# Gathering experts' rows into buffers and adding them on VectorE and GpSimd, in place of transfers that add

### What does this kernel compute?

```python
x = x + attention_0(layernorm(x), ctx)          # 16 heads of 16 channels, 512 columns, rotary
x = x + moe(layernorm(x))                        # 64 experts, 6 for each row of 512
    # eo = down(silu(gate(gx)) * up(gx)) * weight
    # routed = zeros.at[buf_tok].add(eo); out = routed + shared
x = x + attention_1(layernorm(x), ctx)           # the same shape, no rotary
x = x + ffn(layernorm(x))
```

### Which lines change?

From batch 3 on, a round of gathers goes into one of two pairs of new buffers (got) with no add in the transfer. At the same steps VectorE adds the round before to tile 0 of the batch and GpSimd adds it to tile 1; a round's last add, of choice 5, falls in step 1 of the next batch. Batch 2 is collected as before. The moments of batch b + 2 begin at step 2 in place of 1. A few semaphores are merged, among them those of layer one's loads of x.

```diff
+        self.got_in = [[ctx.enter_context(nc.semaphore(f"got_in{p}{t}")) for t in range(CT)] for p in range(2)]
+
+        self.got_added = [self.rows_added, ctx.enter_context(nc.semaphore("got_added"))]
+        self.added_before = [2 * CT * TOP, 0]
 
...
+    def number(self, b, k):
+
+        return TOP * (b - 3) + k
+
+    def gather_on_pool(self, pool, got, b, k):
+        r = self.number(b, k)
+        for t in range(CT):
+            if r >= 2:
+                pool.wait_ge(self.got_added[t], self.added_before[t] + r - 1)
+            pool.sem_inc(self.mem["passed"], 1)
+            pool.indirect_dma_start(out=got[r % 2][t][:], out_offset=None, in_=self.mem["expert_rows"],
+                                    in_offset=self.offset(CT * b + t, k)).then_inc(self.got_in[r % 2][t], 16)
+
+    def add(self, engine, got, b, k, t):
+        r = self.number(b, k)
+        engine.wait_ge(self.got_in[r % 2][t], 16 * (r // 2 + 1))
+        if r >= 1:
+            engine.wait_ge(self.got_added[t], self.added_before[t] + r)
+        X = self.X[:, CT * b + t, :]
+        engine.sem_inc(self.mem["passed"], 1)
+        engine.tensor_tensor(X, X, got[r % 2][t][:], ALU.add).then_inc(self.got_added[t], 1)
+
...
     def stats_on_vector(self, dve, b, t):
-        dve.wait_ge(self.rows_in[b % 2][t], 16 * TOP * (b // 2 + 1))
+        if b < 3:
+            dve.wait_ge(self.rows_in[b % 2][t], 16 * TOP * (b // 2 + 1))
+        else:
+            dve.wait_ge(self.got_added[t], self.added_before[t] + TOP * (b - 2))
...
+            got = [[sb(f"got{p}{t}", [128, N], F32) for t in range(CT)] for p in range(2)]
...
+        def next_round(engine, b, k, t):
+
+            if b < B and t == 1:
+                rows.gather_on_pool(engine, got, b, k)
+            if k > 0 and b < B:
+                rows.add(engine, got, b, k - 1, t)
+            elif k == 0 and 3 < b <= B:
+                rows.add(engine, got, b - 1, TOP - 1, t)
 
...
-                if collected and s == 1 and b + 2 < B:
+                if collected and s == 2 and b + 2 < B:
...
+                if collected and s in ROUNDS:
+                    next_round(dve, b + 3, ROUNDS.index(s), 0)
...
-                    if collected and s in ROUNDS and b + 3 < B:
-                        rows.round_on_pool(pool, b + 3, ROUNDS.index(s))
+                    if collected and s in ROUNDS:
+                        next_round(pool, b + 3, ROUNDS.index(s), 1)
```

More of the change, by code:

```diff
@@ L83, in __init__ @@
         self.X, self.mem, self.x = X, mem, x
-        self.x_in = [ctx.enter_context(nc.semaphore(f"x_in{n}")) for n in range(B // 2)]
+        self.x_in = [ctx.enter_context(nc.semaphore(f"x_in{n}")) for n in range(2)]
     def run_of(self, b):
@@ L91, in on_sync @@
             sp.dma_start(self.X[:, CT * b:CT * (b + 1), :], self.x[b].rearrange("(t p) n -> p t n", p=128))\
-              .then_inc(self.x_in[b // 2], 16)
+              .then_inc(self.x_in[self.run_of(b)], 16)
     def stats_on_vector(self, dve, i):
-        dve.wait_ge(self.x_in[i // (2 * CT)], 32)
+        run = self.run_of(i // CT)
+        dve.wait_ge(self.x_in[run], 16 * (B - 2 if run else 2))
         return dve.bn_stats(self.mem["stats"][:, i, :], self.X[:, i, :])
@@ L272, in attention @@
         bo_set = sem("bo_set")
-        stats_chain = sem("stats_chain")
         qf_set = sem("qf_set")
@@ L744, in _ @@
         def _(dve):
[L745 to L751, removed]
+            chain = Chain(dve, dve_chain)
             def normalise_first():
@@ L789, in cut_first @@
                 dve.tensor_tensor(lo, q, hi, ALU.subtract).then_inc(parts_set, 1)
-            stats_chained = Chain(dve, stats_chain)
             def moments_of_batch(b):
                 for t in range(CT):
-                    stats_chained.begin(rows.stats_on_vector(dve, b, t))
+                    chain.begin(rows.stats_on_vector(dve, b, t))
                     yield
-                stats_chained.done()
+                chain.done()
                 yield from norm.parts(dve, b, slice(CT * b, CT * (b + 1)))
@@ L802, in moments_of_the_rest @@
                 for i in range(2 * CT, TILES):
-                    stats_chained.begin(rows.stats_on_vector(dve, i))
+                    chain.begin(rows.stats_on_vector(dve, i))
                     yield
-                stats_chained.done()
+                chain.done()
                 yield from norm.parts(dve, 1, slice(2 * CT, TILES))
@@ L1070, in mixture @@
         xl_stored = [sem(f"xl_stored{n}") for n in range(AHEAD)]
-        table_clear, scattered, tokens_in = (sem(n) for n in ("table_clear", "scattered", "tokens_in"))
+        table_moved, scattered = sem("table_moved"), sem("scattered")
+        CLEARED, LOADED = 3 * 16, 4 * 16
         route_chain = sem("route_chain")
@@ L1112, in _ @@
             sp.wait_ge(consts_set, CONSTS)
-            sp.dma_start(table.rearrange("(c e) j -> c e j", e=E_N), empty[:]).then_inc(table_clear, 16)
-            sp.dma_start(token_rows[T_N:T_N + 1, :], nought[:]).then_inc(table_clear, 16)
-            sp.dma_start(expert_rows[SLOTS:SLOTS + 1, :], nought[:]).then_inc(table_clear, 16)
+            sp.dma_start(table.rearrange("(c e) j -> c e j", e=E_N), empty[:]).then_inc(table_moved, 16)
+            sp.dma_start(token_rows[T_N:T_N + 1, :], nought[:]).then_inc(table_moved, 16)
+            sp.dma_start(expert_rows[SLOTS:SLOTS + 1, :], nought[:]).then_inc(table_moved, 16)
             def rows_of(tensor, t):
@@ L1127, in _ @@
             sp.wait_ge(scattered, 16 * TOP * TILES)
-            sp.dma_start(tokens[:], table.rearrange("(c e) j -> c e j", e=E_N)).then_inc(tokens_in, 16)
+            sp.dma_start(tokens[:], table.rearrange("(c e) j -> c e j", e=E_N)).then_inc(table_moved, 16)
             def reload_expert(e, r):
@@ L1415, in expert @@
                     expert_out(e - 1, ke - 1, 1 - p)
-            dve.wait_ge(tokens_in, 16)
+            dve.wait_ge(table_moved, LOADED)
             for e in range(3):
@@ L1444, in _ @@
             last.then_inc(consts_set, 1)
-            pool.wait_ge(table_clear, 48)
+            pool.wait_ge(table_moved, CLEARED)
             for t in range(TILES):
@@ L1461, in gather @@
                     .then_inc(gx_in[e % GATHERED], 16)
-            pool.wait_ge(tokens_in, 16)
+            pool.wait_ge(table_moved, LOADED)
             for n in range(AHEAD):
```

### What does the profiler show before the change?

How to read it: one execution, slowest core, us unless ns; L and a number is a source line. 1 busy time by engine, 2 the same in 40 slices (tenths; PEclk the granted TensorE clock), 3 DMA queues, 4 the chain that set the end, 5 groups by cost and what they waited for, 6 DMA issues and landing times. The chain is left out here.

```text
span 1828.4 us, 27524 instructions
## 1 busy us (share of the span) xinstructions
PE 1654.9 (91%) x8892; PEld 848.9 (46%) x8892; DVE 1060.1 (58%) x2324; ACT 852.1 (47%) x1650; POOL 749.6 (41%) x673
## 2 busy tenths in 40 slices
PE   6899999999958996999999947999999999967998
PEld 3333333333317884878878723333333333315664
DVE  6877778877616775222222276768768876603221
ACT  1367766666723442222222212666656675542453
POOL 5747666574012766211121068756675522000000
PEclk8799999999978998999999966999989997667999
DMA  8544455544118100799999488877667653114000
GB/s 201 88 93 94 97 114 115 90 95 93 49 41 281 31 30 22 256 348 349 351 347 354 169 233 137 147 140 157 139 133 146 137 86 77 37 42 150 0 0 12
DMA packets 123006, 250.54 MB, mean 137 GB/s; under 512 B 24722, under 2 KB 26130, under 8 KB 122516
## 3 DMA queue, kind: packets, MB, share of 16 engines
q1 hardware_dynamic: 92724, 189.61, 38.8%
q0 software_dynamic: 20480, 42.04, 11.2%
q10 hardware_dynamic: 9696, 17.57, 2.7%
HBM read 155.15 MB, written 42.64 MB: 108 GB/s over the span
## 5 line engine op out<-in xcount | busy, mean ns | idle before, releaser
L773 DVE TENSOR_REDUCE a1mx<-a1sc 128x1 f32<-128x512 f32 x512 | 329.9, 683 | 129.6 <-PE a1sc L552 129.4
L773 DVE TENSOR_REDUCE a0mx<-a0sc 128x1 f32<-128x512 f32 x512 | 326.5, 683 | 86.2 <-PE a0sc L552 86.1
L717 ACT ACTIVATE a1probs<-a1st 128x512 f32<-128x512 f32 x512 | 276.7, 595 | 191.5 <-PE a1st L573 190.8
L717 ACT ACTIVATE a0probs<-a0st 128x512 f32<-128x512 f32 x512 | 276.4, 595 | 155.7 <-PE a0st L573 154.8
L1230 PEld LDWEIGHTS m0wide<-m0gxT,m0w 128*128 128x128 f32 x1536 | 183.8, 194 | 31.9 <-issue 31.9
L1230 PE MATMUL m0wide<-m0gxT,m0w 128*128 128x128 f32 x1536 | 184.5, 277 | 1.7 <-ACT m0gxT L1283 1.7
L573 PE MATMUL a1st<-a1qst,a1kst 49*128 49x512 f32 x512 | 146.7, 536 | 19.1 <-DMA a1qst<-a1mrow 17.1
L1459 POOL DMA_INDIRECT m0gx<-token_rows,m0tokens x64 | 61.0, 954 | 237.3 <-PE m0tp L1209 226.4
L573 PEld LDWEIGHTS a1st<-a1qst,a1kst 49*128 49x128 f32 x512 | 56.3, 199 | 213.6 <-ACT a1probs L717 128.9
L587 PE MATMUL a1o_ps<-a1probs,a1vz 128*32 128x512 f32 x1024 | 151.6, 667 | 0.2 <-ACT a1probs L717 0.2
L573 PE MATMUL a0st<-a0qst,a0kst 49*128 49x512 f32 x512 | 137.0, 502 | 11.1 <-DMA a0qst<-a0mrow 7.0
(11 more groups left out here) (241 smaller groups left out, 2542.7 us busy)
## 6 DMA issues: line engine op xcount, KB each, us to landing
m0w<-in_gate_up SPq DMA_DIRECT2D x64, 768.0 KB, 6.3
m0w<-in_down SPq DMA_DIRECT2D x64, 256.0 KB, 6.7
expert_rows<-m0eo ACTq DMA_DIRECT2D x64, 256.0 KB, 7.2
a0kst<-a0halves SPq DMA_DIRECT2D x96, 128.0 KB, 4.2
a1kst<-a1halves SPq DMA_DIRECT2D x96, 128.0 KB
a0qst<-a0halves SPq DMA_DIRECT2D x93, 128.0 KB, 4.3
a1qst<-a1halves SPq DMA_DIRECT2D x93, 128.0 KB
a0scr_u<-a0u SPq DMA_DIRECT2D x32, 256.0 KB
```

What stands on the lines that cost most here:

```text
L717: nc.scalar.activation(probs[g % PROBS][:, 2 * pair + e, :], st[:, n % BANKS, :], ACT.Exp, scale=scale).then_inc(exp_set, 1)
L773: dve.tensor_reduce(mx[q % 2][:, col:col + 1], sc[:, sc_use[gs, j] % BANKS, :], AX.X, ALU.max, negate=True).then_inc(max_set, 1)
```

### What were the times without the change?

| | |
|---|---|
| Time, median of 3 | 1834.86 us (1833.86 to 1837.18) |
| The profiled execution | 1830.13 us, span 1828.4 us |
| TensorE busy, mean granted clock | 1654.9 us (91%), 0.919 |
| VectorE / ScalarE / GpSimd busy | 1060.1 / 852.1 / 749.6 us |
| Transfers by GpSimd's queue | 42.04 MB, 11.2% of 16 engines |
| Adding gathers into X | 72, from 1084.4 to 1427.7 us |

### What was expected?

TensorE, busy 95%, was taken to set the pace in layer two's attention. VectorE's adds cost 5 to 7 us, shorter row-maxima waits return 0 to 5, GpSimd comes out even: about 2 us worse, 1836 us, range 1827 to 1844.

### What happened to the run time?

Slower: a run takes 0.98% more time than it did.

The changed kernel is slower by about 1%. Its median is 1841.86 us against 1827.66 us for the kernel before (20 runs each), 14.2 us more. The ratio is 1.0098, with a 95% interval from 1.0068 to 1.0129, so some 18 us. It lies above the ratio of these medians because it leaves out runs in a slow state. A later comparison gave 1.0077 (1.0038 to 1.0116). Single runs of one kernel scatter by 2% and more, and the mean granted clock of TensorE goes with it: 0.933 in the fastest run of the changed kernel, 0.907 in the slowest.

The account below looks back on a forecast made before the run.

Parts of the forecast that it names:

- Slower, by VectorE on the path: Layer two's attention: VectorE's 30 adds, 21 us, put 1 to 1.5 us on the path in each of five batches, 5 to 7 us.
- GpSimd comes out even: Layer two's attention: 60 gathers, each 0.6 us cheaper on GpSimd, pay for its 30 adds of about 1.28 us.
- Few waits for landing: Layer two's attention: gathers leave some three us ahead of the adds, so adds seldom wait for gathered data.
- Plain gathers load the queues as before: Transfer queues: adding gathers, 0.8 us for 256 KB each, already look like plain copies, so queue load should stay.
- 0 to 5 us from the row maxima: Layer two's attention: of TensorE's 11.2 us wait for row maxima, 0 to 5 us were expected to go.
- the rival that the prediction named: Adding transfers delay row maxima; plain ones free 9 of 11.2 us, VectorE's adds hide: about 1827 us; chance of faster 0.27.

### Why the prediction came out too low

A batch of layer two's attention has 16 steps, and it is read here in four quarters: steps 1 to 5, 5 to 9, 9 to 13, and 13 to step 1 of the next batch.

**What cost the time.** Adds on VectorE and adds on GpSimd together used up VectorE's spare time, above all in the steps that compute the moments. With VectorE's adds alone the kernel measured 1.0036 of the time before, with GpSimd's adds alone 1.0033, without either 1.0021, and these three cannot be told from one another or from 1. With both it measured 1.0098 and, in a second comparison, 1.0077. In single traces at the same granted clock of 0.93, the attention of layer two took 477.5 us with VectorE's adds alone and 492.9 with both. A GpSimd operation on a tile holds VectorE's small operations of the moments until it ends: over four batches they took 16.5 us before, 18.0 with VectorE's adds alone, 26.8 with GpSimd's alone and 27.2 with both. Add to that VectorE's own adds, and from step 1 to 5 of a batch, where the moments are computed, it is busy 16.03 of 16.28 us where before it was busy 13.97 of 15.71. TensorE then waits for its maxima, 14.6 us in layer two against 2.9 before.

**What this leaves open.** Against the kernel before, the traces show 7.5 us of loss in the attention of layer two (492.9 against 485.4) and 8.4 us in layer one (460.7 against 452.3). Layer one was as long without any adds (461.8), and its part is not explained.

**Slower, by VectorE on the path: right in kind, wrong in size.** The prediction put 1 to 1.5 us of VectorE's time on the path in each of five batches, 5 to 7 us, and took 0 to 5 us off for shorter waits, a sum of about 2 us (the middles of its two terms give 3.5). The measured loss is 0.0098 of 1834.86, 18 us, which makes 1852.8 us of the time before, past the upper end of 1844. The median of 1841.86 us itself lies below 1844, but beside a kernel before that ran in 1827.66 us and not in 1834.86. The step that failed is the price of VectorE's adds: it counted each at the 683 ns of an undisturbed operation, 21 us, beside moments as they were, and asked how much of that hides. That GpSimd's adds would lengthen VectorE's work was put at nothing. In the changed kernel VectorE's adds take 30.7 us in place of 21, and the moments 41.3 in place of 27.3. On TensorE's path this shows against the same kernel without any adds: steps 1 to 13 of a batch at the full clock took 43.53 us without adds and 47.49 with both, 4.0 us in place of 1 to 1.5. By themselves VectorE's adds do hide: with them alone the same steps took 43.43 us.

**"GpSimd comes out even": right as a sum, wrong as an argument.** Gathers fell to 971 ns, the adds took 1288 ns, and GpSimd's busy time in the whole run went from 749.6 to 756.2 us. But a gather issue was exchanged for a tile operation, and it is the tile operation that is seen to hold VectorE. The same busy time cost a neighbour more. The kernel before already showed it: an operation of the moments on two columns (a1var) took 1015 ns there, which the prediction took for its own length, while in the changed kernel, where it falls at another moment, the same operation takes 152 ns.

**Few waits for landing: right.** No add of VectorE was preceded by idle time, and GpSimd's 30 adds by 0.6 us in all.

**"Plain gathers load the queues as before": wrong, but no gain came of it.** Over the whole run GpSimd's queue moved the same 42.04 MB with 9.2% of the transfer engines in place of 11.2%, and a gather landed after 4.1 us (median) in place of 6.5.

**0 to 5 us from the row maxima: the wait fell by more, but not because the queues were freed.** TensorE's wait for them went from 17.1 to 6.6 us in the changed kernel, where TensorE waits for VectorE instead. With plain gathers and no adds at all it waited 13.6 us for row maxima and 5.4 for halves of the projections, 19.0 in all against 17.1 before, and the kernel was not faster (1.0021). This also answers the rival that the prediction named, that plain gathers free 9 us while VectorE's adds hide: the adds did hide (1.0036 with them alone), and nothing was freed (17.8 us for the two waits there). Without any adds the steps 1 to 13 of a batch ran 2.5 us shorter than before (43.53 against 46.03). The remaining quarter, from step 13 to step 1 of the next batch, gave this back: TensorE waited there for transfers, 2.55 us in one place, and the granted clock of that quarter was 0.77. In the same way, moving VectorE's add of step 11 two maxima earlier in the changed kernel shortened its quarter by 1.3 us and gave no time back (1.0121). In all five variants whose quarter 9 to 13 fell to 13.7 or 13.8 us, four of the quarters 13 to 1 took 70 to 74 us together, in part at granted clocks of 0.77 to 0.91, against 62.8 in the changed kernel and 59.7 before, all eight at the full clock. Why the transfers land later against TensorE in that quarter was not isolated; the gathers of the next batch, the stacks of projections and the row maxima are all issued there.

**A second theory fell too.** VectorE's adds held to 2.24 us look like the cause, but with 30 tile statistics of 0.68 us in their place, which are never held, the kernel was still slower by 1.5% (1.0150, 1.0091 to 1.0210, from six runs). That kernel and the one with GpSimd's adds alone (1.0033, at most 1.0078) differ in VectorE's 30 operations. So VectorE's occupied time, beside moments that are held, is enough for the loss, and held adds are not needed for it.

### What carries over to other kernels?

Work that is handed to GpSimd is not free because GpSimd is idle: look at what VectorE does at the same moment, above all short chained operations. To put GpSimd's tile operations where VectorE only reduces from PSUM is what this suggests; it was not tried here. An engine's spare time is to be read quarter by quarter of the loop and not from its mean; before the change VectorE was at 78% over a stretch, and at 89% in the quarter of the moments, which is the one that filled up, to 98%. When one stretch is made shorter, look whether the next transfer still lands in time, as it can take the gain back.

### What did the runs show of the hardware beyond that?

A VectorE operation on two columns takes 0.15 us when nothing holds it, and up to 1.9 us beside GpSimd's operations on whole tiles. The maxima, which read PSUM, and the statistics of a tile, with one operand in SBUF, stay at 0.68 us. An adding gather costs GpSimd 1.57 us to issue and a plain one 0.97. Without any adds, a quarter in which TensorE waited 2.55 us for a transfer ran at a granted clock of 0.77 and took 22.07 us, where the kernel before took 14.93 us at the full clock.
